# A sorted-edge aggregation: gathers in groups of four and a ring of four groups, instead of groups of two and a ring of eight

## Chip, cores and metric

One Trainium2 chip, one of its cores. The metric is the device time of one execution in microseconds. A profile shows one execution; its span runs from the first to the last instruction.

## What is computed

A graph layer and a routed feed-forward network over N=6250 nodes with 256 features, 200000 edges (src, dst) sorted by dst, and 131072 further edges for the router. The part that matters here is the first:

```python
h = jnp.einsum('nd,od->no', layernorm(x), W) + b
out = jax.ops.segment_sum(h[dst], src, num_segments=N)
x = x + out
```

Each edge adds row dst of h to node src (`row, col = edge_index` with `edge_index = stack([src, dst])`). After it comes a graph attention over the second edge list, which picks two of four experts for each node, and the experts themselves.

## The kernel before

All of h is computed first and stored in HBM as h_d, 280 f32 to a row (256 features and 24 columns for the router). Meanwhile DVE sorts the first 64000 edges by target node (a bitonic net; PE transposes between its levels). The other 136000 edges are a second chunk, sorted beside the edge stage of the first; the router's edges are sorted beside the second.

**The edge stage** walks over the sorted edges. A group (`WIN` = 2) is two indirect gathers by POOL (line 649), each of 128 rows of h_d, one edge to a partition: 256 edges. The first chunk has 250 groups, the second 532: `WINS` = 782. The groups lie in `gathered`, a ring of `RING` = 8 groups. The nodes are NB = 49 blocks of 128. A step pairs one group with one block; when a group's edges end in a new block, a further step takes the same group with the next block. That gives groups + 48 steps in a chunk, 298 and 580: `STEPS` = 878.

In a step, ACT copies the group's target nodes into `step_rows` (line 785, 8 steps ahead), DVE makes one 128x128 one-hot for each gather in one instruction (line 1338, into a ring of RING one-hots), PE multiplies each one-hot with its gathered rows into one PSUM bank (line 977; a ring of PRING = 3 banks; the trace shows two matmul records for one f32 product), and DVE adds the bank to the block's rows (line 1361) three steps later. In the second chunk DVE also keeps statistics of the block (line 1347). DVE spreads the sorts' instructions over the steps by a list of costs (`place`): the second chunk's sort over the steps of the first up to 20 before its end, the router's over the rest. PE and ACT also make a histogram of the router's targets: 1024 digits spread over the steps (lines 790, 791 and 983).

**What holds the order.** POOL issues the gathers of group n only when SP has counted enough free slots (lines 645 and 646). SP's queue has one loop over the groups: it waits until group w has landed and counts it for PE (`note_window`), then reads from a table the step that is the last to use group w-RELEASE, waits until PE has done it, and counts a free slot for POOL (`free_window`). RELEASE is 5. PE waits for the landed count, the one-hot and a free bank.

```python
for w in range(RING):                      # SP, lines 500 to 503
    note_window(0, w)
    if w >= RELEASE:
        free_window(w - RELEASE)
...
if n >= RING:                              # POOL, lines 645 and 646
    pool.wait_ge(slot_free, n - RING + 1)
for t in range(WIN):
...
if k >= RING:                              # DVE spread(k), lines 1336 and 1337
    dve.wait_ge(step_done, k + 1 - RING)
```

After the edge stage come the norm of all nodes (line 1118), the table for the router (stored by SP, line 523), POOL's gathers of 1080 table slices (line 664) beside the experts on PE and ACT, and the final sum.

Of the kernel before, what the change touches and what calls it, by code (L numbers as in the profile page):

```python
# [11 lines left out]
P = 128  # L12
# [63 lines left out]
def gnn_ffn_kernel(nc, x, src, dst, gnn_W, gnn_b, W_gat, att_src, att_dst, b_gat, ln_gamma, ln_beta,  # L76
                   W1, b1, W2, b2, edge_index, out):
    N, D = x.shape
    E1 = src.shape[0]
    E2 = edge_index.shape[1]  # L80
    EXP, _, HID = W1.shape
    HEADS = att_src.shape[0]
    FEAT = HEADS * EXP
# [13 lines left out]
    C_COUNTED = (C_E[0], P * RAW_W[1])  # L97
    C_W = (FIRST_W, SECOND_W)
    assert sum(C_E) == E1
    WIN = 2  # L100
    G = WIN * P
    RING = 8
    PRING = 3
    ROWS_RING = 16
    RELEASE = 5
    LOADS = 4
    C_WINS = [-(-e // G) for e in C_E]
    C_STEPS = [w + NB - 1 for w in C_WINS]
# [25 lines left out]
    with ctx:  # L134
# [9 lines left out]
        def sb(name, shape, dt=F32):  # L144
            return ctx.enter_context(nc.sbuf_tensor(name, shape, dt))
# [78 lines left out]

        gathered = sb("gathered", [P, RING, WIN, DX])
        flat = gathered[:, :, :, :].rearrange("p r t c -> p (r t c)")
        hidden = flat[:, 0:2 * FC * CHT * P].rearrange("p (s f c) -> p s f c", s=2, f=FC)
        mid = sb("mid", [P, RING * WIN * P])
        onehot = mid[:, :].rearrange("p (r t c) -> p r t c", r=RING, t=WIN)
        junk = sb("junk", [P, RAW_W[1]], BF16)  # L230
        yst = mid[:, :].rearrange("p (s n c) -> p s n c", s=2, n=CHT)
        step_iota = sb("step_iota", [P, C_STEPS[1]])
        xn = flat[:, 0:4 * D].rearrange("p (u c) -> p u c", u=2)
        xT = flat[:, 4 * D:8 * D].rearrange("p (u c) -> p u c", u=2)
        hst = flat[:, 8 * D:8 * D + 4 * DX].rearrange("p (u t c) -> p u t c", u=2, t=2)
# [3 lines left out]
        node_iota = sb("node_iota", [P, 64])  # L239
        step_rows = sb("step_rows", [P, ROWS_RING, WIN])  # L240
        split_all = sb("split_all", [P, P])
# [69 lines left out]
        def s(name):  # L311
            if name not in S:
                S[name] = sem(name)
            return S[name]
# [17 lines left out]
        tiles_ready, rows_ready, landed, slot_free = s("tiles_ready"), s("rows_ready"), s("landed"), s("slot_free")  # L332
        rows_in = [s(f"rows_in{j}") for j in range(RING)]
        onehot_ready, step_done, step_added = s("onehot_ready"), s("step_done"), s("step_added")
# [25 lines left out]
        fin_slot = ([weights[:, q * PAIR:(q + 1) * PAIR] for q in range(EXP * (KC * HID + FC * D) // PAIR)]  # L360
                    + [flat[:, q * PAIR:(q + 1) * PAIR] for q in range(RING * WIN * D // PAIR)])
        fin_slot = [a.rearrange("p (t e c) -> p t e c", t=2, e=EXP) for a in fin_slot]
# [32 lines left out]
        def place(entries, first, last):  # L395
            total = sum(COST.get(entry[0], 0.7) for _, entry in entries)
            where, at, spent = [], first, 0.0
            for net, entry in entries:
                at = max(at, first + int((last - first - 8) * spent / total))
                if entry[0] == "turn":  # L400
                    where.append((at, net, ("begin", *entry[1:])))
                    at += 1
                    where.append((at, net, ("end", *entry[1:])))
                else:
                    if entry[0] == "flags":
                        at += 4
                    where.append((at, net, entry))
                spent += COST.get(entry[0], 0.7)
            assert at <= last
            return where  # L410
# [5 lines left out]
        route = [("route", ("keys",))] + [("route", st) for st in PLANS["route"][0]] + [("route", ("save",)), ("route", ("flags",))]  # L416
        SIDE = place(second, RING, C_STEPS[0] - 20)
        SIDE += place(route, SIDE[-1][0] + 2, STEPS - 24)
# [19 lines left out]
        def _(sp):  # L438
# [49 lines left out]
            store_h(UNITS - 1, 0)  # L488

            def note_window(i, j):  # L490
                sp.wait_ge(rows_in[j], 32 * i + 32)
                sp.sem_inc(landed, 1)  # L492

            def free_window(w):
                steps = sp.value_load(free_tab[0:1, bass.ds(w, 1)], min_val=1, max_val=STEPS)  # L495
                sp.wait_ge(step_done, steps)
                sp.sem_inc(slot_free, 1)

            sp.wait_ge(tab_ready, 1)
            for w in range(RING):  # L500
# [3 lines that stand above are left out]
            turn_over = (WIN_FROM[1] + RELEASE) // RING  # L504
            with sp.Fori(1, turn_over) as i:
                for j in range(RING):
                    note_window(i, j)
                    free_window(i * RING + j - RELEASE)
            for j in range(RING):
                w = turn_over * RING + j  # L510
                note_window(turn_over, j)
                if w - RELEASE == WIN_FROM[1]:
                    sp.wait_ge(tab_ready, 2)
                free_window(w - RELEASE)
            with sp.Fori(turn_over + 1, WINS // RING) as i:
# [73 lines left out]
        def _(pool):  # L589
# [14 lines left out]

            nc.gpsimd.iota(thr[:, :], [[-P, NBP]], base=0, channel_multiplier=0,
                           allow_small_or_imprecise_dtypes=True).then_inc(consts, 1)
            nc.gpsimd.iota(step_iota[:, :], [[1, C_STEPS[1]]], base=0, channel_multiplier=0,
                           allow_small_or_imprecise_dtypes=True).then_inc(consts, 1)
            nc.gpsimd.iota(mark_iota[:, :], [[1, ROUTE_MARKS]], base=0, channel_multiplier=ROUTE_MARKS).then_inc(consts, 1)
            nc.gpsimd.iota(node_iota[:, :], [[P, 64]], base=0, channel_multiplier=1,  # L610
# [72 lines left out]
        def _(act):  # L683
# [63 lines left out]
            for turn, (_, cur, way) in enumerate(TURNS["first"]):  # L747
                for u in UNIT_AT[turn]:
                    unit(u)
                    if signs_done < NBP:  # L750
                        count_signs(signs_done)
                        signs_done += 1
                turn_copies("first", cur, way)
                if turn in VAR_GAP:
                    deviations(VAR_GAP[turn])
# [897 lines left out]
```

## Time and profile before

| | us |
|---|---|
| median of 3 runs (lowest, highest) | 3830.95 (3829.47, 3833.56) |
| the profiled execution | 3831.67 |
| its span | 3829.9 |
| POOL busy, PE busy, DVE busy, ACT busy | 2734.8, 2486.5, 2100.5, 1210.4 |
| first and last gather of the edge stage (start) | 210.3, 2264.9 |
| mean granted TensorE clock | 0.821 |

The profiled execution is 0.7 us above the median. Busy time on POOL is the time in which it generates a gather's descriptors; the landing comes later and is told apart as DMA. A start is counted from the span's start.

### The profile page before, as it was taken

What the parts mean: (1) busy time and instruction counts of PE and PEld (TensorE: products, weight loads), DVE (VectorE), ACT (ScalarE), POOL (GpSimd) and SP (SyncE); (2) the same over time, 40 slices, a digit from 0 to 9 for tenths busy, and PEclk for the clock granted to TensorE, in tenths of its full rate; (3) what the DMA queues carried; (4) which work ended last, traced back from release to release, by engine and by line L of the source; (5) the groups of instructions that cost most, each with busy time, mean ns of one, the idle gap of its engine ahead of it and who ended that gap; (6) DMA issues with size and microseconds to landing.
All of it is one profiled execution on the core that took longest, in us unless ns stands there. A gap on an engine that the chain in (4) does not pass through costs nothing.

```text
span 3829.9 us, 49664 instructions
## 1 busy us (share of the span) xinstructions
PE 2486.5 (65%) x8325; PEld 1518.3 (40%) x8325; DVE 2100.5 (55%) x5722; ACT 1210.4 (32%) x3766; POOL 2734.8 (71%) x2767
## 2 busy tenths in 40 slices
PE   3767777676667767666766668767656767666620
PEld 2434444444444444444444435434333434333310
DVE  8767777776666667666667653322222222323139
ACT  4354444444333343433434313222122222212210
POOL 3467777777777777777777767777777777777740
PEclk8888888888888787888788878988888889888865
DMA  4133333344444444444444443222222222222227
GB/s 157 44 100 106 107 105 107 104 110 111 111 112 113 112 110 112 112 111 112 111 113 112 123 117 80 49 45 43 39 43 39 47 41 49 39 43 43 39 81 269
DMA packets 183665, 346.90 MB, mean 91 GB/s; under 512 B 50188, under 2 KB 116037, under 8 KB 183472
## 3 DMA queue, kind: packets, MB, share of 16 engines
q0 software_dynamic: 111232, 238.27, 26.5%
q1 hardware_dynamic: 70976, 105.31, 7.7%
q8 instruction: 76, 1.25, 0.1%
q10 hardware_dynamic: 1264, 1.11, 0.1%
q14 instruction: 117, 0.96, 0.1%
HBM read 284.26 MB, written 60.26 MB: 90 GB/s over the span
## 4 chain that ended last, share of the span: by engine, by line
POOL 46%; DMA 22%; issue 19%; DVE 4%; SPq 4%; PE 2%; ACT 1%; DVEq 0%; POOLq 0%; ACTq 0%
POOL big L664 27%; DMA gathered<-h_d,big 22%; POOL gathered L649 19%; SPq L495 4%; POOL big L678 1%; PE ps L898 1%; DVE big L1623 1%; ACT junk L710 1%; DVE big L1091 1%; PE ps L977 0%; DVE big L1092 0%; DVE big L1081 0%; DVE big L1082 0%; PE ps L887 0%; DVE stats L1239 0%
## 5 line engine op out<-in xcount | busy, mean ns | idle before, releaser
L649 POOL DMA_INDIRECT gathered<-h_d,big x1564 | 1579.4, 1010 | 488.3 <-issue 322.9
L977 PE MATMUL ps<-gathered,mid 128*128 x3512 | 1316.9, 514 | 613.1 <-SPq L492 397.6
L664 POOL DMA_INDIRECT big<-tab_d,big x1080 | 1028.1, 952 | 329.1 <-issue 329.1
L977 PEld LDWEIGHTS ps<-gathered,mid 128*128 128x128 f32 x3512 | 747.2, 235 | 994.4 <-issue 857.5
L1015 PE MATMUL ps<-late,weights 128*128 128x512 f32 (+1 forms) x832 | 410.3, 644 | 399.2 <-ACT gathered L833 391.3
L1361 DVE TENSOR_TENSOR big<-big,ps 128x280 f32 x878 | 388.4, 442 | 511.4 <-PE ps L977 496.4
L790 ACT ACTIVATE oh_hi<-digit_axis,big 128x64 bf16<-128x64 f32 x1024 | 349.3, 341 | 667.2 <-PE ps L983 666.1
L1477 DVE COPY big<-edge_idx 128x30 int32 x33 | 6.3, 190 | 795.0 <-DMA big<-tab_d,big 795.0
L1338 DVE SCALAR_TENSOR_TENSOR mid<-ps,big,step_rows 128x256 f32<-128x256 f32 x878 | 415.0, 473 | 8.8 <-ACT step_rows L785 0.5
L1024 PE MATMUL ps<-weights,gathered 128*128 128x256 f32 x1568 | 390.8, 392 | 39.1 <-ACT gathered L833 39.1
L1015 PEld LDWEIGHTS ps<-late,weights 128*128 128x128 f32 x832 | 166.4, 215 | 619.4 <-ACT gathered L833 421.7
L791 ACT ACTIVATE oh_lo<-digit_axis,big 128x128 bf16<-128x128 f32 x1024 | 396.4, 387 | 0.0
L1024 PEld LDWEIGHTS ps<-weights,gathered 128*128 128x128 f32 x1568 | 281.7, 189 | 158.5 <-ACT gathered L833 80.3
L1347 DVE BATCH_NORM_STATS2 big<-big x580 | 247.9, 427 | 87.8 <-DVE big L1361 3.5
L838 ACT ACTIVATE mid<-ps 128x1024 f32<-128x1024 f32 (+1 forms) x52 | 50.6, 974 | 509.7 <-PE ps L1025 509.7
L785 ACT ACTIVATE step_rows<-big 128x2 f32 x878 | 167.3, 192 | 118.4 <-DVE mid L1338 53.4
L1081 DVE TENSOR_TENSOR big<-big 128x576 f32<-128x576 f32 (+1 forms) x301 | 200.3, 665 | 3.0
L1082 DVE TENSOR_TENSOR big<-big 128x576 f32<-128x576 f32 (+1 forms) x301 | 197.5, 656 | 0.0
L833 ACT ACTIVATE gathered<-ps,b1s 128x512 f32<-128x512 f32 (+1 forms) x208 | 133.8, 661 | 197.1 <-PE ps L1015 196.2
L983 PE MATMUL ps<-oh_hi,oh_lo 128*128 128x64 bf16 x1024 | 173.3, 208 | 0.0
L693 ACT ACTIVATE big<-ps 128x512 f32<-128x512 f32 x45 | 26.9, 597 | 406.4 <-PE ps L920 230.2
L983 PEld LDWEIGHTS ps<-oh_hi,oh_lo 128*128 128x128 bf16 x1024 | 115.4, 113 | 100.2 <-issue 21.3
(289 smaller groups left out, 1896.2 us busy)
## 6 DMA issues: line engine op xcount, KB each, us to landing
gathered<-h_d,big POOLq DMA_INDIRECT x1564, 2.8
y_d<-mid SPq DMA_DIRECT2D x48, 512.0 KB, 2.8
big<-tab_d,big POOLq DMA_INDIRECT x1080, 2.4
weights<-y_d SPq DMA_DIRECT2D x16, 1024.0 KB, 8.2
sums_d<-big SPq DMA_DIRECT2D x36, 360.0 KB, 2.4
gathered<-y_d SPq DMA_DIRECT2D x8, 1024.0 KB, 8.4
h_d<-gathered SPq DMA_DIRECT2D x25, 280.0 KB, 2.2
xT_d<-gathered SPq DMA_DIRECT2D x25, 256.0 KB, 2.1
```

The costliest lines, as they stand in the source:

```text
L649: nc.gpsimd.indirect_dma_start(gathered[:, n % RING, t, :], None, h_d[:, :], bass.IndirectOffsetOnAxis(ap=tile_cols[c][:, at:at + 1], axis ...
L664: nc.gpsimd.indirect_dma_start(edge_ring[:, g, q, :], None, tab_d[:, :], bass.IndirectOffsetOnAxis(ap=gat_slot[:, g, q:q + 1], axis=0)).th ...
L790: nc.scalar.activation(oh_hi[:, q % HQ, :], digit_axis[:, 0:64], ACT.Sign, bias=dig_hi[:, q:q + 1])
L791: nc.scalar.activation(oh_lo[:, q % HQ, :], digit_axis[:, :], ACT.Sign, bias=dig_lo[:, q:q + 1]).then_inc(digit_ready, 1)
L977: last = nc.tensor.matmul(ps_step[k % PRING], onehot[:, k % RING, t, :], flat[:, bass.ds(slot + t * DX, DX)], start=(t == 0), stop=(t == W ...
L983: nc.tensor.matmul(ps_hist, oh_lo[:, q % HQ, :], oh_hi[:, q % HQ, :], start=False, stop=False).then_inc(digit_done, 1)
L1015: last = nc.tensor.matmul(bank(f % 2)[:, 0:T], w1s[:, e, k, f * P:(f + 1) * P], xc[:, 0:tiles, k * P:(k + 1) * P], start=(k == 0), stop=(k ...
L1024: nc.tensor.matmul(y, hidden[:, e % 2, f, n * P:(n + 1) * P], w2s[:, e, f, :], start=(f == 0), stop=False)
L1081: V.tensor_tensor(tlo, lo, hi, ALU.min)
L1338: V.scalar_tensor_tensor(out=onehot[:, k % RING, :, :], in0=ps_iota.unsqueeze(1).to_broadcast([P, WIN, P]), scalar=block_base[:, k:k + 1], ...
L1347: V.bn_stats(nodes[:, bass.ds(last_col[0] + DX, 6)], nodes[:, bass.ds(last_col[0], D)]).then_inc(stats_in, 1)
L1361: V.tensor_tensor(nodes[:, bass.ds(col, DX)], nodes[:, bass.ds(col, DX)], ps_step[k % PRING], ALU.add).then_inc(step_added, 1)
```

## The change

`WIN` goes from 2 to 4: a group is four gathers and 512 edges, a step four one-hots and four products. `RING` goes from 8 to 4 groups, `RELEASE` from 5 to 3; the ring's bytes stay. The groups become 125 and 266, the steps 173 and 314. Landings of a group are counted with 16 for each of its gathers. The table of step numbers is allocated at 512 columns, as a later stage borrows it, and filled up to the step count.

```diff
-    WIN = 2
+    WIN = 4
     G = WIN * P
-    RING = 8
+    RING = 4
     PRING = 3
     ROWS_RING = 16
-    RELEASE = 5
+    RELEASE = 3
     LOADS = 4
...
-        step_iota = sb("step_iota", [P, C_STEPS[1]])
+        step_iota = sb("step_iota", [P, max(C_STEPS[1], 4 * P)])
...
             def note_window(i, j):
-                sp.wait_ge(rows_in[j], 32 * i + 32)
+                sp.wait_ge(rows_in[j], 16 * WIN * i + 16 * WIN)
                 sp.sem_inc(landed, 1)
...
-            nc.gpsimd.iota(step_iota[:, :], [[1, C_STEPS[1]]], base=0, channel_multiplier=0,
+            nc.gpsimd.iota(step_iota[:, 0:C_STEPS[1]], [[1, C_STEPS[1]]], base=0, channel_multiplier=0,
                            allow_small_or_imprecise_dtypes=True).then_inc(consts, 1)
```

## Rows read from the trace of the kernel before

**Rows 1.** The page: the chain's shares by engine.

```profile
POOL 46%; DMA 22%; issue 19%; DVE 4%; SPq 4%; PE 2%; ACT 1%; DVEq 0%; POOLq 0%; ACTq 0%
```

**Rows 2.** Busy time by stretch, with the columns in the first line.

```profile
core 0: us, PE busy (x) PEld busy (x) DVE busy (x) ACT busy (x) POOL busy (x), PEclk, DMA share, GB/s
...
350.00:600.00 250.00, 177.02 (x680) 116.13 (x679) 196.67 (x381) 106.14 (x433) 193.95 (x185) 0.87 0.39 106
...
1500.00:2000.00 500.00, 341.63 (x1192) 221.47 (x1191) 344.33 (x777) 194.04 (x775) 382.39 (x387) 0.82 0.42 112
...
2600.00:3700.00 1100.00, 702.55 (x2114) 386.05 (x2112) 276.78 (x1335) 222.31 (x272) 822.29 (x865) 0.84 0.23 47
```

**Rows 3.** Line 649, the gathers of the edge stage: duration, idle time before, landing.

```profile
L649 POOL DMA_INDIRECT gathered<-h_d,big x1564: 942/946/1770, 210.3 to 2264.9; - x196
...
  issue: 322.9, 1060
  SPq L497: 153.2, 503
...
DMA to landing us min/median/max: 2.7/2.8/4.7
```

**Rows 4.** Timeline of some gathers (idle time before in brackets), with DVE beside one.

```profile
1502.53 0.95 POOL L649 DMA_INDIRECT gathered<-h_d,big  x1 [0.30 <-SPq L497]
...
1503.58 0.75 DVE L1081 TENSOR_TENSOR big<-big 128x576 f32<-128x576 f32 x1
...
1503.78 1.37 POOL L649 DMA_INDIRECT gathered<-h_d,big  x1 [0.30 <-issue]
```

**Rows 5.** The chain in the edge stage: from landings to later gathers (start, us, what).

```profile
1498.78 2.82 DMA gathered<-h_d,big
...
1502.36 0.17 issue
...
1503.78 3.28 DMA gathered<-h_d,big
...
1507.93 0.02 SPq L497
```

**Rows 6.** The chain where POOL stood idle before a gather: two places.

```profile
207.75 2.25 DMA h_d<-gathered
210.00 0.28 issue
...
3652.00 0.76 issue
```

**Rows 7.** Groups of instructions: count, busy us, mean ns, idle before and releasers.

```profile
L664 POOL DMA_INDIRECT big<-tab_d,big x1080 | 1028.1, 952 | 329.1 <-issue 329.1
L977 PE MATMUL ps<-gathered,mid 128*128 x3512 | 1316.9, 514 | 613.1 <-SPq L492 397.6
L1338 DVE SCALAR_TENSOR_TENSOR mid<-ps,big,step_rows 128x256 f32<-128x256 f32 x878 | 415.0, 473 | 8.8 <-ACT step_rows L785 0.5
L1361 DVE TENSOR_TENSOR big<-big,ps 128x280 f32 x878 | 388.4, 442 | 511.4 <-PE ps L977 496.4
L1347 DVE BATCH_NORM_STATS2 big<-big x580 | 247.9, 427 | 87.8 <-DVE big L1361 3.5
L1081 DVE TENSOR_TENSOR big<-big 128x576 f32<-128x576 f32 (+1 forms) x301 | 200.3, 665 | 3.0
L983 PE MATMUL ps<-oh_hi,oh_lo 128*128 128x64 bf16 x1024 | 173.3, 208 | 0.0
L983 PEld LDWEIGHTS ps<-oh_hi,oh_lo 128*128 128x128 bf16 x1024 | 115.4, 113 | 100.2 <-issue 21.3
```

**Rows 8.** Timeline of PE: two steps of two products each.

```profile
229.01 1.21 PE L977 MATMUL ps<-gathered,mid 128*128 x4 [0.47 <-issue]
...
1509.84 2.23 PE L977 MATMUL ps<-gathered,mid 128*128 x4 [1.27 <-SPq L492]
```

**Rows 9.** DMA issues: count, median us to landing (the line for line 664).

```profile
big<-tab_d,big POOLq DMA_INDIRECT x1080, 2.4
```

## The prediction

> **What bounds the kernel now.** I read the shares of the page and its chain first, then a table by stretch, then the line that the chain names, and last the timeline and the chain inside the edge stage.
>
> The page gives POOL the largest share of the chain, 46%, followed by landings with 22% [rows 1]. The table by stretch shows that this is not one stage but two: between 350 and 2000 us POOL is busy for 76 to 78% of each stretch with the DMA engines at about 0.4, and from 2600 us on it is busy for 75% with 47 GB/s [rows 2]. The first is the edge stage, which the change touches; the second gathers table rows at line 664 and is left as it is.
>
> In the edge stage the 1564 gathers of line 649 start between 210.3 and 2264.9 us: 2054.6 us for 1563 intervals, 1.31 us each. They are 946 ns long in the median, and in front of them POOL sat for 322.9 us on issue and for 153.2 us on SP's line 497 [rows 3]. That second entry looks like a wait for a free slot, but it is spread over 503 gathers, 0.30 us each, and the timeline shows the same 0.30 us in front of every gather, whoever is named behind it [rows 4]. So POOL never waited for a slot once the stage ran: a gather is 0.95 us, the gap 0.30, the cadence 1.25. What raises the mean to 1.31 is collisions: a gather that started 0.20 us into DVE's minimum of two SBUF operands took 1.37 us [rows 4]. The gathers of line 664, beside less DVE work, have a mean of 952 ns [rows 7]; here it is 1.31 less 0.30, 1010 ns.
>
> The chain names landings and SP for the same reason that it names the 0.30 us: at the moment of a gather's start some release by SP is always near [rows 5]. The code says which one counts. Group n waits for slot_free of n-RING+1, and SP gives that right after it has noted group n-RING+RELEASE. With 8 and 5 that is group n-3, so three groups, six gathers, can be on their way; the release comes when n-2 and n-1 still have four gathers to issue. This is the margin that the change spends.
>
> **The change, part by part.** Groups become 125+266=391 instead of 250+532=782, steps 125+48+266+48=487 instead of 878, gathers stay 500+1064=1564, and the ring holds 16 gathers as before.
>
> 1. *RING 4, RELEASE 3.* Group n now waits for the note of group n-4+3=n-1. POOL may issue the first gather of a group only after the last gather of the group before has landed and SP has passed it on. One group is in flight, and the four terms that lay side by side stand in a row:
> - Three gathers behind the first: the cadence is 1.25 us free of collisions and 1.31 with today's [rows 3, 4]. DVE's sort work stays the same, but POOL will generate for about half the time instead of three quarters, so I take two thirds of the excess: 1.29, thus 3.87 us (bounds 3.75 and 3.93).
> - The last gather's landing: 2.7 to 4.7 us after its start, median 2.8 [rows 3]; with collisions 2.85 (bounds 2.7 and 3.28, the collided one in the chain [rows 5]).
> - SP: from landing at 1498.78+2.82=1501.60 to its release at 1502.36 is 0.75 us: it loads the step number from its table and checks it; the other release took 0.89 [rows 5]. The step that it then waits for belongs to group n-4, long done. Bounds 0.74 and 0.89.
> - POOL's start after the release. No gather of today shows it, as none waits for a slot. Nearest are two gathers at which POOL stood idle: 0.28 us after a landing, and 0.76 us after the waits of lines 675 and 676 [rows 6]. I take 0.28, the row of the same line; it can't be below 0.
>
> Sum 3.87+2.85+0.75+0.28=7.75 us for a group; ends 7.19 and 8.86 if every term stood at its end at once. Four gathers take 4 x 1.31=5.24 now. The first four groups are not held, so group 3 starts 12 x 1.31=15.7 us into the stage, group 390 after 387 more periods, its last gather 3.87 later: 15.7+387 x 7.75+3.87=3019 us, against 2054.6. That is **+964 us**.
>
> On the landing, the Trainium skill's page "DMA: Bandwidth & Descriptors", section "Anatomy of one DMA — SWDGE (gpsimd) path", gives a fixed 2.0 us and bytes/436e3 for such a DMA. For a gather's 143 KB that is an estimate of 2.33 us, and with it in place of 2.85 the stage would be 201 us shorter, 4596 in all; no run here shows the two parts of it, and the sum keeps the rows' figure.
>
> 2. *Steps of four products.* PE does 487 x 4=1948 products instead of 878 x 2=1756. Two products take 1.21 us in the one row and 2.23 in the other [rows 8], and the granted clock of the stage, 0.82 to 0.87 of full [rows 2], lies between its two levels, 1.2 and 2.4 GHz. A group has on average 1948/391=4.98 products, 3.0 to 5.6 us, inside 7.75. PE waited 397.6 us for landings already [rows 7], so it is ahead. With the period covering it: nothing. Without the cover it would be rival B.
>
> 3. *DVE and ACT.* The one-hot of 512 columns costs between 0.47 and 0.95 us instead of 0.47 [rows 7]; there are 391 fewer of it, of the 0.44 us add and of ACT's copy. In a group DVE does 1.25 steps of at most 0.95+0.44+0.43=1.82 us, 2.3 us, and the sorts. The second chunk's sort must now end within 153 steps instead of 278, but these steps last longer: some 113 groups of 7.75 are 876 us. Line 1081, half of the near exchanges of all three sorts, is busy for 200 us [rows 7]; with the far ones and the other half I estimate 300 us for one sort. Nothing on the path. What it saves on DVE is not on the path either.
>
> 4. *Order on the queues.* Behind SP's note stand only the next note and, after the loop, the table's store. Behind POOL's wait stand the next group's gathers and nothing else; PE waits for them, DVE for PE. The second chunk's row numbers are due 20 steps before the first chunk's end; 173 steps hold 125 groups, so that is up to 14 groups ahead of POOL's group 125, some 75 us or more. The iota of 314 instead of 580 columns comes before everything: nothing.
>
> 5. *The end.* After the last landing PE has four products instead of two, 2 us more at the slower of the two rates [rows 8]; the rest of the chain stays.
>
> Sum on the profiled execution: 3831.7+964+2=4797.7. The median of the runs shown is 0.7 us below it: **4797**.
>
> **The rivals.**
> - *A, the forecast: one group in flight, 7.75 us each.* 4797.
> - *B, PE sets the pace in the first chunk.* There a group has 173/125=1.38 steps, 5.5 products: at the slower rate 6.2 us, with 0.47 us in front of each step [rows 8] 0.6 more, 2.57 digits a step of 0.21+0.11 us [rows 7] 1.1, the sort's transposes about 0.6: 8.5 us. Then 125 groups cost 0.75 us more, 4890. For it: single steps at that rate occur today [rows 8]. Against it: the granted clock of the stage [rows 2] says that most steps are faster, and the ring absorbs three groups of lag.
> - *C, landings get quicker in a quieter queue.* The gathers of line 664 land in 2.4 us, those here in 2.8 [rows 3, 9], with 47 against 112 GB/s [rows 2]. If load makes this difference, the period falls by 0.4 us, 155 us in all: 4643. Against it: those rows are 24 words long, not 280, and the last gather of a group still follows three others at 1.25 us. The Trainium skill's page "DMA: Bandwidth & Descriptors", section "Latency and other measured facts", says that a lighter load on HBM makes the fixed cost smaller; the two rows agree in direction, but can't part it from the row length.
> - *D, faster.* If the release did come before the fourth gather has been generated, POOL would stay without a gap, and fewer DVE instructions would leave it free of collisions: 1564 x 1.25=1955 us, 100 less, 3732. The point is the landing plus SP plus start, 3.9 us, against a gap of 0.30: it needs the counting above to be off by at least one group. The wait counts say otherwise.
> - *That the change doesn't do what it says*: had the waits kept three groups in flight, nothing on the path would be left of it and the time would stay near 3832; but RING and RELEASE stand in the wait counts themselves.
>
> **How the numbers follow.** A 0.80, B 0.06, C 0.11, D 0.02, and 0.01 for no change. The time is A's. The range: its lower edge is C's 4643 with 0.06 us a group less for collisions that stay out, 23 us, so 4620; its upper edge has POOL's start half-way to the 0.76 of the other row and SP at its 0.89, 0.38 us a group, 147 us, so 4950. It takes in B and C; all terms at their ends at once, and D, are left out. A difference of under 0.2%, 8 us, could not be told from no change: faster 0.02, same 0.01, slower 0.97.
>
> **What would show it.** Right: line 649 idles on SP's line 497 (or the landing behind it) once a group, about 2.9 us (7.75 less 3.87 and 0.95), 387 times, 1100 us in all; its starts span about 3020 us; POOL's cadence inside a group is 1.25 to 1.31; SP's wait for landings stays the longest of its queue; PE's wait for SP's line 492 grows. Wrong: that idle time missing (D); PE's step_done named in POOL's or SP's wait instead of landings (B); a median landing near 2.4 (C).

## The result, and the profile after

The changed kernel takes 4781.84 us (median of 4 runs, 4775.79 to 4783.07), the kernel before 3830.21 on the same chip: 1.2481 times, 95% interval 1.2465 to 1.2496. The forecast was 4797, slower, in a range of 4620 to 4950.

The page of the changed kernel: the span, shares of the chain, then groups of instructions: POOL's two kinds of gathers, PE's products and DVE's one-hot (count, busy us, mean ns, idle before and its main releaser).

```profile
span 4780.7 us, 42076 instructions
...
POOL 46%; DMA 24%; issue 20%; SPq 4%; DVE 4%; PE 2%; ACT 1%; DVEq 0%; POOLq 0%; ACTq 0%
...
L649 POOL DMA_INDIRECT gathered<-h_d,big x1564 | 1522.5, 973 | 1498.8 <-SPq L497 1125.2
L977 PE MATMUL ps<-gathered,mid 128*128 x3896 | 1577.9, 572 | 1302.6 <-SPq L492 1238.1
...
L664 POOL DMA_INDIRECT big<-tab_d,big x1080 | 1026.7, 951 | 329.2 <-issue 329.2
...
L1338 DVE SCALAR_TENSOR_TENSOR mid<-ps,big,step_rows 128x512 f32<-128x512 f32 x487 | 359.7, 739 | 7.9 <-DVE big L1082 0.9
```

The chain's shares hardly differ from those of before [rows 1], though the kernel is a quarter longer: shares don't tell a landing that is hidden behind POOL's work from one that stands in the row, one after the other with it. Line 649 does. Its own view:

```profile
L649 POOL DMA_INDIRECT gathered<-h_d,big x1564: 940/946/1701, 206.6 to 3214.8; - x196
its engine sat idle before it (us, times) until:
  SPq L497: 1125.2, 387
  issue: 361.5, 1176
  DMA h_d<-gathered: 12.1, 1
...
DMA to landing us min/median/max: 2.7/2.8/4.3
```

Against [rows 3]: the entry for SP's line 497 was 153.2 us over 503 gathers, 0.30 each, which is the gap in front of any gather. Now it is 1125.2 us over 387 gathers, 2.91 each: one real wait in each of the 391 groups but the first four. The starts span 3214.8-206.6=3008.2 us against 2054.6. The span grew by 950.8: 953.6 in this stage, 0.9 after the last gather (1565.9 against 1565.0), and the stage began 3.7 us earlier.

The chain of the changed kernel in the middle of the stage (start, us, what) shows what stands in the row:

```profile
2002.63 2.72 DMA gathered<-h_d,big
2005.39 0.04 issue
2005.43 0.07 SPq L495
2005.50 0.04 issue
2005.54 0.28 SPq L495
2005.82 0.03 issue
2005.85 0.15 SPq L495
...
2006.13 0.26 issue
2006.39 0.94 POOL gathered L649
2007.33 0.30 issue
2007.64 0.94 POOL gathered L649
2008.58 0.30 issue
2008.88 0.94 POOL gathered L649
2009.82 0.30 issue
2010.13 2.80 DMA gathered<-h_d,big
...
2013.68 0.26 issue
2013.94 0.94 POOL gathered L649
```

From 2006.39 to 2013.94 is one period, 7.55 us: three cadences to 2010.13, 2.80 to the landing at 2012.93, 0.75 on SP to 2013.68, 0.26 until POOL starts. No PE, DVE or ACT is in it.

### The profile page after: what moved, and what is told of

It reads as the page before. It is cut to its first block, busy times and chain, and to the rows that moved or that the text cites. A ratio compares the mean times of both kernels' runs of the same rounds, so it can differ in the third digit from the quotient of the medians.

```text
span 4780.7 us, 42076 instructions
## 1 busy us (share of the span) xinstructions
PE 2743.8 (57%) x8707; PEld 1772.7 (37%) x8707; DVE 1811.5 (38%) x4673; ACT 1147.7 (24%) x3375; POOL 2677.1 (56%) x2767
## 4 chain that ended last, share of the span: by engine, by line
POOL 46%; DMA 24%; issue 20%; SPq 4%; DVE 4%; PE 2%; ACT 1%; DVEq 0%; POOLq 0%; ACTq 0%
POOL gathered L649 24%; DMA gathered<-h_d,big 23%; POOL big L664 21%; SPq L495 4%; POOL big L678 1%; DVE big L1623 1%; PE ps L898 1%; ACT junk L710 1%; DVE big L1091 0%; DVE big L1081 0%; PE ps L977 0%; DVE big L1092 0%; DVE big L1082 0%; PE ps L887 0%; DVE stats L1239 0%
## 5 line engine op out<-in xcount | busy, mean ns | idle before, releaser
L649 POOL DMA_INDIRECT gathered<-h_d,big x1564 | 1522.5, 973 | 1498.8 <-SPq L497 1125.2
L977 PE MATMUL ps<-gathered,mid 128*128 x3896 | 1577.9, 572 | 1302.6 <-SPq L492 1238.1
L977 PEld LDWEIGHTS ps<-gathered,mid 128*128 128x128 f32 x3896 | 1018.3, 274 | 1668.7 <-issue 1383.1
L1361 DVE TENSOR_TENSOR big<-big,ps 128x280 f32 x487 | 216.5, 444 | 1775.4 <-PE ps L977 1774.0
L1338 DVE SCALAR_TENSOR_TENSOR mid<-ps,big,step_rows 128x512 f32<-128x512 f32 x487 | 359.7, 739 | 7.9 <-DVE big L1082 0.9
L1347 DVE BATCH_NORM_STATS2 big<-big x314 | 134.1, 427 | 47.1 <-DVE big L1361 0.7
L1507 DVE TENSOR_TENSOR_SCAN big<-big 128x30 f32<-128x30 f32 x720 | 149.7, 287 | 1.3
L1025 PE MATMUL ps<-b2s,ones 1*128 1x256 f32 x392 | 136.0, 426 | 0.0
L785 ACT ACTIVATE step_rows<-big 128x4 f32 x487 | 92.1, 193 | 117.5 <-DVE mid L1338 67.4
```

The costliest lines, as they stand in the source:

```text
L649: nc.gpsimd.indirect_dma_start(gathered[:, n % RING, t, :], None, h_d[:, :], bass.IndirectOffsetOnAxis(ap=tile_cols[c][:, at:at + 1], axis ...
L977: last = nc.tensor.matmul(ps_step[k % PRING], onehot[:, k % RING, t, :], flat[:, bass.ds(slot + t * DX, DX)], start=(t == 0), stop=(t == W ...
L1338: V.scalar_tensor_tensor(out=onehot[:, k % RING, :, :], in0=ps_iota.unsqueeze(1).to_broadcast([P, WIN, P]), scalar=block_base[:, k:k + 1], ...
L1361: V.tensor_tensor(nodes[:, bass.ds(col, DX)], nodes[:, bass.ds(col, DX)], ps_step[k % PRING], ALU.add).then_inc(step_added, 1)
```

## The experiments

Unless a run says otherwise, a time is the median of four runs; beside them the kernel before took 3830 to 3836 us.

**The changed kernel with an earlier release.**

```diff
-    RELEASE = 3
+    RELEASE = 2
```

> The changed kernel with RELEASE 2: group n waits for the landing of n-2, not of n-1, and for PE to have done n-4 by then. Theory (one group in flight is the whole cost): the release needs 2.85+0.75+0.28=3.9 us after the last gather of n-2 has started, and POOL is busy with n-1 for 5.2 us, so the wait is hidden again; the time comes back to 3800 to 3900 us, idle time of line 649 on SP's line 497 below 150 us. Rival (groups of four make PE the bound): PE needs 4.98 products of 0.75 us, 1.25 gaps of 0.47 and digits of 0.8, 5.1 us a group; if it is slower, at the lower clock 6.9 us, the stage is 391 x 6.9=2700 us and the time about 4470. Rival (SP, DVE or something else of the change costs it): stays near 4780.

Measured 3808.53 us, 0.9945 of the kernel before (0.9929 to 0.9962). Groups of four, the ring of four and the steps of four products all stay; only the release moves by one group, and the whole loss is gone. Line 649:

```profile
L649 POOL DMA_INDIRECT gathered<-h_d,big x1564: 942/946/1929, 206.2 to 2240.2; - x196
its engine sat idle before it (us, times) until:
  issue: 475.8, 1562
...
  SPq L497: 0.3, 1
```

The wait on line 497 is one gap of 0.3 us. With everything that waits hidden, the kernel is a little faster than before: the stage is 2034.0 us instead of 2054.6, a gather's mean 997 ns instead of 1010. PE kept up: had it set the pace, the time would have come near that rival's 4470.

> The changed kernel with RELEASE 1: group n waits for the landing of n-3, but SP waits for PE to have done w-1 before it notes w+1. Theory: POOL would be free for landings, but PE must end a group before the next but one is noted, so PE's lag sets the pace at times: 3800 to 4000 us. If the landing wait of one group were not the cost, it would stay near 4780.

With `RELEASE = 1` it is 3812.18 us, ratio 0.9956 (0.9939 to 0.9972), the same within the two intervals. That PE must end group w-1 before SP notes w+1 costs nothing that shows.

**The kernel before with a later release.** Groups of two, ring of eight.

```diff
-    RELEASE = 5
+    RELEASE = 7
```

> The kernel before with RELEASE 7: group n waits for the landing of n-1, with groups still of two and a ring of eight. Theory: one group in flight, a period of 1.29+2.83+0.75+0.26=5.13 us, 774 of them and 21 us for the first eight: stage 3990, against 2055, so 5765 us (5700 to 5830). If the ring's size or the group's width were the cause and not the release, it would stay near 3830.

A single run of 5784.37 us, so without an interval; it is 1954 us above the kernel before, where runs of any one kernel here differ by at most 12. Line 649 of this kernel:

```profile
L649 POOL DMA_INDIRECT gathered<-h_d,big x1564: 940/944/1700, 209.1 to 4218.6; - x196
its engine sat idle before it (us, times) until:
  SPq L497: 2273.5, 774
```

2273.5/774=2.94 us a group, the same wait as in the changed kernel, twice as often. So neither the ring's size nor the group's width makes it; with one group in flight, groups of four halve the number of waits.

> The kernel before (groups of two, ring of eight) with RELEASE 6: group n waits for the landing of n-2. Between the last gather of n-2 and POOL's readiness for n lie three cadences, 3.75 to 3.93 us, and the release needs 2.8 to 2.85+0.75+0.26=3.8 to 3.9. Theory: right at the edge, 3830 to 3890 us, POOL's gaps before a group mostly 0.30 and some longer. If a start after a release cost 0.76 instead of 0.26, each group would wait 0.4 more, 782 x 0.4=310, about 4140.

Measured 3902.74 us, ratio 1.0193 (1.0176 to 1.021), 13 us above the upper end that was expected. The stage is 2123.0 us long, 68 more than before. Line 649 of this kernel:

```profile
L649 POOL DMA_INDIRECT gathered<-h_d,big x1564: 940/946/1530, 207.5 to 2330.5; - x196
...
  SPq L497: 232.4, 513
```

On line 497 that is 0.45 us a gap, where the kernel before had 0.30 [rows 3]. Counted gap by gap in the trace, 311 of the 774 groups behind the first ring wait longer than 0.35 us, 75 us in all beyond the usual gap; in the kernel before none does. This is the point where the release stops being hidden: three cadences, 3.75 to 3.93 us, against 3.8 to 3.9 for landing, SP and start. The price of 0.76 for a start after a release would have given 4140 and is out.

**SP's part.** The changed kernel, with the table read before the landing is awaited (the new function only; SP's loops call it in place of `note_window` and `free_window`):

```diff
+            def note_and_free(i, j, w):
+                steps = load_steps(w)
+                note_window(i, j)
+                sp.wait_ge(step_done, steps)
+                sp.sem_inc(slot_free, 1)
...
```

> The changed kernel; SP reads the step number from its table before it waits for the landing instead of after it, all else alike. Theory (landing, SP and start lie in a row): the read and its check, 0.62 us of the 0.75, leave each of 387 periods, 240 us: about 4540 (4510 to 4570). If SP's part is hidden beside something, it stays near 4780.

Measured 4530.23 us, 251.6 less than the changed kernel. Its chain at the same place:

```profile
2004.82 2.85 DMA gathered<-h_d,big
...
2007.71 0.05 issue
2007.76 0.02 SPq L501
2007.78 0.26 issue
2008.03 0.95 POOL gathered L649
```

From the landing at 2007.67 to the release at 2007.78 are 0.11 us instead of 0.75. The read is in the row, and it could be taken out of it.

**POOL waits itself.** RELEASE 2, and

```diff
                         pool.wait_ge(slot_free, n - RING + 1)
+                        pool.wait_ge(rows_in[(n - 1) % RING], 16 * WIN * ((n - 1) // RING) + 16 * WIN)
```

> The changed kernel with RELEASE 2, and POOL itself waits for the landing of n-1 before group n: still one group in flight, but without SP between. Theory: the period falls by SP's 0.75 us to 7.0, 387 x 0.75=290 us: about 4490 (4460 to 4520). If SP is not in the row: near 4780. If not the landing but RELEASE itself were the cost, it would be at the time of the kernel with RELEASE 2.

A miss: 4704.45 us, 77 less than the changed kernel and not 290. SP is out of the row, as the trace shows a wait of line 647 at 2003.02, right behind the landing at 2002.99; but the gather after it starts at 2003.76 only. The line of its separate waits, and two gathers of its timeline:

```profile
L647 POOLq EVENT_SEMAPHORE  x387: 17/17/43, 228.8 to 3127.1; - x194
...
2000.11 0.94 POOL L650 DMA_INDIRECT gathered<-h_d,big  x1 [0.30 <-issue]
2003.76 0.94 POOL L650 DMA_INDIRECT gathered<-h_d,big  x1 [2.71 <-SPq L497]
```

The releaser in brackets is SP's nearest signal and not what held it. The second of the two waits stands in the trace as an instruction of its own (line 647, 387 times), ahead of the gather, which carries the other. So the next kernel has them in the other order.

> The kernel in which POOL waits itself for the landing, with the two waits in the other order, so that the wait for the landing is the one that the gather carries and the wait for the slot stands before it as an instruction of its own. In the first form the trace shows the landing's wait as an instruction of its own and the gather 0.74 us after it. Theory (a gather that carries its wait is prepared while it waits and starts 0.26 us after the release; behind a separate wait it needs 0.74): the period falls to 3.85+2.85+0.26=6.96 us, about 4490 (4460 to 4520). Rival (what POOL itself waits for a landing costs 0.74, in whatever form): 4704 again.

Measured 4495.14 us. The chain of this kernel:

```profile
2002.84 2.80 DMA gathered<-h_d,big
2005.64 0.26 issue
2005.90 0.55 POOL gathered L650
```

The landing's wait in the gather itself costs 0.26 us, in an instruction of its own 0.74. This tells apart the two ends that the prediction had for POOL's start [rows 6]: in the trace of the kernel before, the gather with 0.28 carries a wait, on the landing it follows, and the one with 0.76 comes behind separate waits of lines 675 and 676, which ended last. The Trainium skill's page "Perfetto Trace Analysis", section "DMA Instruction — SWDGE (GPSIMD)", describes an instruction that is decoded and pushed into a wait queue, waits for its semaphores there, and leaves the sequencer free for the next. The 0.26 us of a gather that waits in this way agree with it; that the 0.74 are what decoding still costs behind a separate wait is argued, not shown.

**PE's part.** Two of the four products of each step left out:

```diff
-                for t in range(WIN):
+                for t in range(0, WIN, 2):
...
-                                            start=(t == 0), stop=(t == WIN - 1))
+                                            start=(t == 0), stop=(t == WIN - 2))
```

> The changed kernel with two of the four products of each step left out (the second and the fourth; the sums then miss their edges). Theory: PE only waits for landings, the period is POOL's and the landing's: 4782 within 10 us, less 2 us at the end of the stage. Rival B (PE sets the pace, at least in the first chunk): 974 products fewer at 0.6 to 1.1 us; where PE was the bound, tens to hundreds of us go.

Measured 4788.25 us: leaving out half of PE's products in the stage bought nothing. From 600 to 3000 us, first the changed kernel, then this one (columns: length, PE, PEld, DVE, ACT, POOL busy, granted clock, DMA share, GB/s):

```profile
600.00:3000.00 2400.00, 1335.20 (x4358) 937.52 (x4357) 908.97 (x1662) 639.88 (x2448) 1208.95 (x1244) 0.72 0.27 75
```

```profile
600.00:3000.00 2400.00, 937.89 (x2823) 612.68 (x2824) 910.06 (x1661) 639.89 (x2444) 1212.94 (x1240) 0.55 0.27 75
```

POOL's column differs by 4 us and the DMA share not at all, PE's falls by 397 us, and the granted clock with it.

**Collisions.** With RELEASE 2, the maximum of the exchanges in the two sorts beside the stage replaced by a copy of one operand (the nearer exchanges; the farther ones are changed alike, but for the odd rest of a row):

```diff
-                    done(V.tensor_tensor(thi, lo, hi, ALU.max))
+                    if net == "first":
+                        done(V.tensor_tensor(thi, lo, hi, ALU.max))
+                    else:
+                        done(V.tensor_copy(thi, hi))
...
```

> The kernel with RELEASE 2; in the sorts beside the edge stage the maximum of each exchange is left out and its place filled by a copy of one operand (the sorted order is lost, the number of gathers, groups and steps stays). Theory (DVE instructions with two operands in SBUF lengthen POOL's gathers, 83 us in all beyond 944 ns each): half of these instructions go, 25 to 45 us off 3808, and the mean gather falls from 997 to about 975 ns. Rival (a copy holds POOL up as much, or the gathers are lengthened by something else): 3800 to 3815.

As a whole inconclusive: 4306.04 us, for a reason of its own. The exchanges now lose keys and repeat others, and the gathers of the second chunk land late. Line 649 of this kernel:

```profile
  SPq L497: 476.2, 255
...
DMA to landing us min/median/max: 2.7/6.7/9.6
```

And its stretch from 1500 to 2000 us, with the columns of [rows 2]:

```profile
1500.00:2000.00 500.00, 305.64 (x1003) 215.08 (x1003) 191.53 (x383) 148.31 (x571) 288.06 (x300) 0.72 1.00 87
```

The DMA engines are busy all the time at 87 GB/s, where the kernel before moved 112 at 0.42 [rows 2]; so even two groups in flight don't hide so late a landing. Up to 849 us, in the first chunk, whose own sort is untouched while the second's runs beside it, the median landing is still 2.8 us and line 649 never waits for SP; from 1000 us on it is 7.2 us, with 450.1 us of waits.

So the first chunk can be read by itself. Its 500 gathers have a mean of 1016 ns, against 1025 in the kernel with RELEASE 2; what they take beyond 944 ns each falls from 41 to 36 us, where the theory had about half of it go. With RELEASE 2, the gathers of this chunk that overlap a maximum but no minimum have a mean of 1136 ns (31 of them); those that overlap a copy in its place have 1005 (44). A copy lengthens a gather less, but little of the whole is won.

The traces also say which instructions lengthen a gather. In the kernel before, 589 of the 1564 gathers overlap a sort's minimum or maximum (lines 1081, 1082, 1091 and 1092); their mean is 1107 ns, and they are 275 of the 290 gathers over 1050 ns. The other 975 have a mean of 951, and 760 of these, beside nothing but the step's own DVE instructions (lines 1338, 1361 and 1347), 946. So what lengthens a gather is the sorts' exchanges and hardly ever the one-hots and sums, of which the change makes fewer. This is counted from overlaps; no run took the exchanges out with the gathers left as they are.

## Why the prediction was right, and where it was off

- *One group in flight.* Right, and shown from both sides: the loss goes with RELEASE 2 in the changed kernel and comes with RELEASE 7 in the one before. The wait counts of the code had decided it, not a busy share.
- *The four terms.* Cadence: gathers of 973 ns and a gap of 0.307 (361.5/1176), 1.28 against the 1.29 forecast; of what the gathers take beyond 944 ns each, 46 of 103 us stayed, where two thirds were forecast. Landing: median 2.8, in the chain 2.72 and 2.80, against 2.85. SP: 0.75 as forecast, and with the read alone moved out of the row 251.6 us went, where the 0.62 of the read and its check had been priced at 240. Start: 0.26 against 0.28. The mean period is (3008.2-15.7-3.8)/387=7.72 against 7.75. The wait was forecast as 2.9 us, 387 times, 1100 us in all; it is 2.91, 387, 1125.2. The stage grew by 953.6 instead of 964, the tail by 0.9 instead of 2, and the head's 3.7 us less were not forecast. Together the time is 15 us below the forecast.
- *Rival B* didn't happen. PE did get slower, its records have a mean of 572 ns against 514 [rows 7], but it only waited: 1238.1 us for SP's line 492 against 397.6, and half of the products was worth nothing.
- *Rival C* is out. The median landing is 2.8 us at 75 GB/s as it was at 112 [rows 2, 3], and still 2.8 with RELEASE 7 in the kernel before, where 56 GB/s are moved between 600 and 4000 us; the 2.4 of line 664 [rows 9] does not come from a lighter load of this size. The rule of the Trainium skill's page "DMA: Bandwidth & Descriptors", section "Latency and other measured facts", that a lighter load lowers the fixed cost, doesn't show between these three in the 0.1 us of the view. Nor did the estimate of 2.33 us that the prediction worked out from the same page's section "Anatomy of one DMA — SWDGE (gpsimd) path" hold here; the measured 2.8 decides.
- *Rival D*: its price needs the release to be hidden. RELEASE 2 hides it, and the stage is then 2034.0 and not 1955 us: most of the collisions stay, as the sorts do. That rival had it that fewer DVE instructions leave POOL free of them, but those that became fewer are not those that collide.
- *What cost nothing*: the one-hot of 512 columns takes 739 ns, inside 0.47 to 0.95. The fewer steps gave nothing on the path here. With the release hidden the kernel is 0.5% faster than before; the gathers' mean of 997 against 1010 ns is 20 of the 20.6 us that the stage lost. The overlaps with the sorts' exchanges hold nearly all of it: 555 gathers with a mean of 1082 ns instead of 589 with 1107. Why these meet less, with as many exchanges as before, is not shown.

## What to carry to other kernels

A ring's depth in bytes says little: count, from the wait constants, how many transfers may be on their way when the next one is asked for, and compare the time that the issuer still has work with the landing plus each hop up to the issuer's start. Here, from the start of the last gather that is waited for, 3.9 us had to be hidden. Up to POOL's next need of a slot lie five cadences, 6.4 us, with RELEASE 2 (the 5.2 us expected for that kernel leave out this gather's own), three, 3.8 to 3.9 us, in the kernel before with RELEASE 6, where some of the waits begin to show, and with RELEASE 3 only one, 1.28. When groups are made larger and the ring is shortened to fit, the release distance has to be set anew; with it, this change is a small gain. Where a wait does stand in the row, take reads and checks out of the signalling queue's part, and let the waiting instruction carry its wait.

## What the runs showed of the hardware that was not expected

- A gather that carries its wait started 0.26 us after the release, one with that wait in an instruction ahead of it 0.74, in kernels that differ in the order of two source lines (4495.14 against 4704.45 us).
- Gathers of the kernel with repeated keys landed in 6.7 us in the median instead of 2.8 (7.2 from 1000 us on, 2.8 in the untouched first chunk), with the DMA engines' share at 1.00 and 87 GB/s. That many partitions read the same rows is argued from the edit; that it makes the landing was not tested apart.
- The granted clock fell with PE's work in the stage, and the last step of it cost 6 us at most (4788.25 against 4781.84): 0.82 before [rows 2], 0.72 after, 0.55 with half of the products, all between the levels of 1.2 and 2.4 GHz.
- Gathers beside a minimum or maximum of the sorts take 1107 ns in the mean in the kernel before, those beside the step's own DVE instructions 946.
